# A four-layer gated transformer kernel: rotation of the first attention by a partition shuffle, keys of two batches side by side

## The diff under test

In the first attention the swapped weights and their projections are gone. VectorE reads a projection twice, multiplies it by (shuffled) sines and by cosines, and then swaps neighbouring partitions of the first product with a shuffle; GpSimd adds as before. The softmax of the first attention takes the form that the fourth had: VectorE computes the negated maximum, and ScalarE takes four exponentials per group, one per head, with that maximum as bias and with the sum of each head as a second output. Keys of the first and the second attention are projected for two batches in one matmul of 154 columns, for a quarter of the heads at a time; the first two such fills stand ahead of all others. The tile for the second pair of batches shares its memory with the expert weights of the third layer, which load after the second attention. The hardware loops of all attentions are unrolled, and the copy of the context that they needed is gone.

```diff
 PROJECTIONS = {
-    0: [("q", 0), ("qs", 0), ("k", 0), ("ks", 0), ("q", 1), ("qs", 1), ("k", 1), ("ks", 1), ("v", 0), ("v", 1)],
+    0: [("q", 0), ("k", 0), ("q", 1), ("k", 1), ("v", 0), ("v", 1)],
     1: [("q", 0), ("k", 0), ("q", 1), ("k", 1), ("v", 0), ("v", 1)],
     3: [("qk", 0), ("v", 0)],
...
-SPREAD = {0: (3, 3, 2, 2), 1: (2, 1, 1, 2), 3: (1, 0, 0, 1)}
+SPREAD = {0: (2, 1, 1, 2), 1: (2, 1, 1, 2), 3: (1, 0, 0, 1)}
 HIDDEN_BLOCKS = {0: 2, 1: 2, 2: 4, 3: 4}
 SHARED = 0
+PARTNERS = [p ^ 1 for p in range(32)]
...
         qT = [sb(f"qT{j}", [128, 8, S]) for j in range(2)]
-        kM = [sb(f"kM{j}", [128, H, K]) for j in range(2)]
+        spare = sb("spare", [128, 2 * H * K])
+        pairs = [sb("pairs", [128, 2, H, K])[:, :, :, :], spare[:, :].rearrange("p (b h k) -> p b h k", b=2, h=H)]
...
-        cb = [sb(f"cb{j}", [D, K]) for j in range(2)]
...
         row = {n: 2 * 128 * HIDDEN_BLOCKS[n] + HIDDEN_BLOCKS[n] if n else 2 * D for n in range(4)}
-        we = {n: [sb(f"we{n}{j}", [128, row[n]]) for j in range(2)] for n in range(3)}
+        we = {n: [sb(f"we{n}{j}", [128, row[n]]) for j in range(2)] for n in range(2)}
+        we[2] = [spare[:, row[2] * j:row[2] * (j + 1)] for j in range(2)]
...
         want("w0q", w["L0q"][:, :], A["L0_xattn_Wq"])
-        want("w0qs", w["L0qs"][:, :], A["L0_xattn_Wq_swapped"])
         want("cos", cos[:, :], A["rope_cos"])
         want("cos", sin[:, :], A["rope_sin"])
         want("w0k", w["L0k"][:, :], A["L0_xattn_Wk"])
-        want("w0ks", w["L0ks"][:, :], A["L0_xattn_Wk_swapped"])
         want("w0v", w["L0v"][:, :], A["L0_xattn_Wv"])
         want("mask", maskI[:, :, :], A["mask_BxSxS2_ik0"].rearrange("b q k -> q b k"))
...
                     after(sp, attn[1].use("Y", 0, B - 1))
+                    for j in range(2):
+                        for name, columns in EXPERT_PARTS[2].items():
+                            sp.dma_start(we[2][j][:, columns], A["L2_experts"][j][:, columns]).then_inc(sem(f"ld_{name}_2{j}"), 16)
...
+                extra(s, NG - 1)
+
+            for f in m.ahead:
+                project(-1, 1, f)
             for f in range(len(m.fills)):
                 project(0, 0, f)
             begun()
-            for s in (0, 1):
+            for s in range(B + 1):
                 step(s, s % 2)
-            with eng.Fori(1, B // 2 - 1) as i:
-                for j in range(2):
-                    step(2 * i + j, j)
-            for s in range(B - 2, B + 1):
-                step(s, s % 2)
+
...
                 elif kind == "qk":
-                    nc.tensor.matmul(bank[:, 0:S], w["L3q"][:, :], xb, start=True, stop=True)
-                    last = nc.tensor.matmul(bank[:, S:S + K], w["L3k"][:, :], cxb, start=True, stop=True)
-                else:
-                    rhs, width = (xb, S) if kind[0] == "q" else (cxb, K)
+                    nc.tensor.matmul(bank[:, 0:S], w["L3q"][:, :], xnT[:, b, :], start=True, stop=True)
+                    last = nc.tensor.matmul(bank[:, S:S + K], w["L3k"][:, :], cxT[:, b, :], start=True, stop=True)
+                elif kind[0] == "q":
                     for i in range(4):
                         o = part * 512 + i * 128
-                        last = nc.tensor.matmul(bank[:, i * width:(i + 1) * width], w[f"L{n}{kind}"][:, o:o + 128], rhs,
+                        last = nc.tensor.matmul(bank[:, i * S:(i + 1) * S], w[f"L{n}{kind}"][:, o:o + 128], xnT[:, b, :],
                                                 start=True, stop=True)
+                else:
+                    pair, heads = key_slot(b, part)
+                    for i in range(2):
+                        o = 64 * (heads + 2 * i)
+                        last = nc.tensor.matmul(bank[:, 2 * i * K:2 * (i + 1) * K], w[f"L{n}{kind}"][:, o:o + 128],
+                                                cxT[:, 2 * pair:2 * pair + 2, :], start=True, stop=True)
...
@@ -745,16 +756,16 @@
 
                             projected(pe, b, False)
                             if n == 0:
-                                pe.wait_ge(sem("roped"), 6 * b + 6)
+                                pe.wait_ge(sem("roped"), roped_to(b, 3 if b < B - 1 else 2))
                             elif n == 1:
-                                pe.wait_ge(sem("k_low"), 2 * b + 2)
+                                pe.wait_ge(sem("k_low"), 2 * min(b + 2, B))
                             else:
                                 pe.wait_ge(sem("k_spread"), b + 1)
                         if m.wide:
                             for i in range(2):
                                 h = G * g + 2 * i
                                 last = nc.tensor.matmul(bank[:, 2 * i * K:2 * (i + 1) * K], qT[j][:, h // 2, :],
-                                                        kM[j][:, h:h + 2, :], start=True, stop=True)
+                                                        pairs[b // 2 % 2][:, b % 2, h:h + 2, :], start=True, stop=True)
...
                 kind, part = m.fills[f]
                 use = m.use("F", f, b)
-                if f == 0 and not isinstance(b, int):
-
-
-
-                    for k in m.PROJECTED:
-                        v.wait_ge(filled[k], m.before(k, b - 1))
-                    v.tensor_scalar(cb[j][:, :], one(cxT, b), 1.0, None, ALU.mult).then_inc(sem(f"cb{n}"), 1)
                 if n == 0 and kind != "v":
-                    is_k, is_swapped = kind[0] == "k", kind.endswith("s")
+                    is_k = kind == "k"
                     pair, width = 2 * part + is_k, K if is_k else S
-                    if not is_swapped:
-
-                        done = 6 * b + {0: -2, 1: 0, 2: 1, 3: 3}[pair]
-                        if positive(done):
-                            v.wait_ge(sem("roped"), done)
+                    owner = (b, pair - 2) if pair >= 2 else (b - 1, pair + 2)
+                    if owner[0] >= (-1 if is_k else 0):
+                        v.wait_ge(sem("roped"), roped_to(*owner))
+                    bank = read(v, use)[:, 0:4 * width].rearrange("p (n t) -> p n t", n=4)
+                    across, along = rope[pair % 2][:, 1, :, 0:width], rope[pair % 2][:, 0, :, 0:width]
+                    for to, table, done in ((across, sin, sem("crossed")), (along, cos, taken[use[0]])):
+                        v.scalar_tensor_tensor(to, bank, 1.0 if is_k else m.scale, table[:, 0:width].unsqueeze(1).to_broadcast([128, 4, width]),
+                                               ALU.mult, ALU.mult).then_inc(done, 1)
+                    v.wait_ge(sem("crossed"), turned_to(b, pair))
+                    v.stream_shuffle(across, across, PARTNERS).then_inc(sem("turned"), 1)
+                if n == 1 and kind == "k":
+
                     bank = read(v, use)
-                    table = (sin if is_swapped else cos)[:, 0:width].unsqueeze(1).to_broadcast([128, 4, width])
-                    v.tensor_tensor(rope[pair % 2][:, int(is_swapped), :, 0:width],
-                                    bank[:, 0:4 * width].rearrange("p (n t) -> p n t", n=4), table, ALU.mult)\
-                     .then_inc(taken[use[0]], 1)
-                if n == 1 and kind == "k":
-
-                    bank = read(v, use)
+                    pair, heads = key_slot(b, part)
                     for e, done in ((0, sem("k_low")), (1, taken[use[0]])):
                         p_ = slice(64 * e, 64 * e + 64)
-                        v.tensor_copy(kM[j][p_, 8 * part + e:8 * part + 8:2, :],
-                                      bank[p_, 0:4 * K].rearrange("p (n t) -> p n t", n=4)).then_inc(done, 1)
+                        v.tensor_copy(pairs[pair % 2][p_, :, heads + e:heads + 4:2, :],
...
                     if m.masked:
                         bias = (bias0 if n == 0 else bias3)[:, bass.ds(b, 1), :].to_broadcast([S, G, K])
                         v.tensor_tensor(group, raw, bias, ALU.add).then_inc(taken[use[0]], 1)
                         raw = group
-                    if n == 3:
+                    if m.masked:
                         if weights:
                             invert(*before)
                         after(v, use)
...
                     if weights:
                         invert(*before)
                     v.wait_ge(sem(f"max{n}"), NG * b + (g + 1))
                     v.tensor_tensor(group, raw, mx[:, g, :].unsqueeze(2).to_broadcast([S, G, K]), ALU.subtract)\
-                     .then_inc(sem(f"shifted{n}") if m.masked else taken[use[0]], 1)
+                     .then_inc(taken[use[0]], 1)
...
-                if kind == "X" and n == 3:
+                if kind == "X" and m.masked:
                     a.wait_ge(sem(f"max{n}"), NG * b + (g + 1))
                     for i in range(G):
                         last = nc.scalar.activation(pr[:, g, i, :], sc[:, g, i, :], ACT.Exp, bias=mx[:, g, i:i + 1],
                                                     accum_out=total[:, g, i:i + 1])
                     last.then_inc(sem(f"probs{n}"), 1)
...
```

(73 more changed lines are left out.)

28 lines of the change are left out of this document (7 added, 21 removed).

## What the kernel has to compute

```python
def rope(x):
    ...
    x1, x2 = (x[..., 0::2], x[..., 1::2])
    out_even = x1 * cos - x2 * sin
    out_odd = x1 * sin + x2 * cos
    return jnp.stack([out_even, out_odd], axis=-1).reshape(x.shape)
...
Q = (q @ Wq).reshape(b, ql, N_HEAD, QK_DIM)      # 16 heads of 64
K = (k @ Wk).reshape(b, kl, N_HEAD, QK_DIM)
V = (v @ Wv).reshape(b, kl, N_HEAD, V_DIM)
Q, K = (rope(Q), rope(K))
attn = jnp.einsum('bqhd,bkhd->bhqk', Q / scale, K)
attn = jnp.where(mask[:, None, :, :] == 0, -INF, attn)
attn = jax.nn.softmax(attn, axis=-1)
out = jnp.einsum('bhqk,bkhd->bqhd', attn, V).reshape(b, ql, N_HEAD * V_DIM)
return out @ Wo
```

## The kernel as it stood

| | us |
|---|---|
| time, median of 3 runs (lowest, highest) | 737.39 (734.07, 739.23) |
| the profiled execution: its own time | 735.91 |
| its span | 734.2 |
| TensorE busy (PE), 4639 matmul records | 638.8 (87%) |
| VectorE busy (DVE) | 414.8 (57%) |
| ScalarE busy (ACT) | 299.9 (41%) |
| GpSimd busy (POOL) | 166.5 (23%) |
| mean granted TensorE clock, share of full | 0.908 |
| DMA, 34.55 MB | 47 GB/s over the span |

### Profiler output for the unedited kernel

One profiled execution on the slowest core, in us unless ns is written; L12 is line 12 of the kernel. 1 busy time (PEld: TensorE's weight loads), 2 busy tenths in 40 slices (PEclk: granted clock), 3 DMA queues, 4 the chain that ended last, 5 costly groups with the idle time before them and its releaser, 6 DMA issues.

```text
span 734.2 us, 14055 instructions
## 1 busy us (share of the span) xinstructions
PE 638.8 (87%) x4639; PEld 540.0 (74%) x4639; DVE 414.8 (57%) x1311; ACT 299.9 (41%) x818; POOL 166.5 (23%) x211
## 2 busy tenths in 40 slices
PE   5999999969979999986999888999998787876296
PEld 4788888757967788765898667899987454555286
DVE  4877777764667566785434646211134577686232
ACT  1243333332034545433443011544442688871164
POOL 5533333310030000122120303121201312224234
PEclk9999999998999999978899756899999698986599
DMA  8500000003149800000114000010100000000462
GB/s 269 137 2 1 1 0 0 2 20 103 37 99 218 169 1 0 1 0 1 26 41 159 15 1 0 7 53 29 57 15 0 1 2 0 1 1 22 123 185 84
DMA packets 33688, 34.55 MB, mean 47 GB/s; under 512 B 8160, under 2 KB 26972, under 8 KB 33637
## 3 DMA queue, kind: packets, MB, share of 16 engines
q1 hardware_dynamic: 31301, 30.22, 15.7%
q10 hardware_dynamic: 1472, 2.10, 0.9%
q0 software_dynamic: 864, 1.59, 0.6%
HBM read 23.59 MB, written 10.76 MB: 47 GB/s over the span
## 4 chain that ended last, share of the span: by engine, by line
PE 68%; DVE 14%; ACT 6%; issue 4%; DMA 4%; POOL 2%; SPq 1%; ACTq 1%; POOLq 0%; DVEq 0%
PE bank L1231 15%; PE bank L709 10%; PE bank L720 6%; PE bank L756 5%; PE bank L771 4%; PE bank L764 4%; PE bank L700 3%; PE bank L1211 3%; PE bank L1213 3%; PE bank L1212 3%; ACT pr L961 3%; DVE xn L536 2%; DVE pr L861 2%; DVE stats L514 2%; PE bank L650 1%
## 5 line engine op out<-in xcount | busy, mean ns | idle before, releaser
L1231 PEld LDWEIGHTS bank<-we,hT 128*128 128x128 f32 x1024 | 121.1, 194 | 3.2 <-DMA we<-in_L_experts 0.7
L1231 PE MATMUL bank<-we,hT 128*128 128x128 f32 x1024 | 121.5, 278 | 0.5 <-DMA we<-in_L_experts 0.5
L1389 DVE SCALAR_TENSOR_TENSOR x<-bank,r_cb,x 128x128 f32<-128x128 f32 x192 | 54.1, 344 | 117.8 <-PE bank L1231 117.6
L529 POOL TENSOR_TENSOR rstd<-ve,exponent 128x1 f32<-128x1 f32 (+1 forms) x56 | 34.6, 618 | 296.6 <-DVE ve L519 296.6
L1298 ACT ACTIVATE hT<-bank,we 128x512 f32<-128x512 f32 x96 | 64.5, 688 | 81.1 <-PE bank L1213 81.0
L974 ACT ACTIVATE pT<-bank 77x512 f32<-77x512 f32 x96 | 56.4, 588 | 79.3 <-PE bank L764 79.0
L764 PE MATMUL bank<-ident,pr 128*77 128x128 f32 x384 | 61.9, 286 | 15.3 <-DVE pr L861 15.2
L764 PEld LDWEIGHTS bank<-ident,pr 128*77 128x77 f32 x384 | 47.8, 156 | 30.9 <-issue 20.2
L756 PE MATMUL bank<-kM,qT 128*128 128x154 f32 x256 | 49.8, 318 | 7.1 <-DVE sc L893 6.0
L861 DVE TENSOR_TENSOR pr<-pr,rc 128x308 f32<-128x308 f32 x96 | 52.8, 550 | 0.1
L756 PEld LDWEIGHTS bank<-kM,qT 128*128 128x128 f32 x256 | 37.3, 196 | 13.9 <-DVE sc L893 7.6
(11 more groups left out here) (258 smaller groups left out, 1224.4 us busy)
## 6 DMA issues: line engine op xcount, KB each, us to landing
sent<-far SPq DMA_DIRECT2D x1, 8514.0 KB, 42.5
we<-in_L_experts SPq DMA_DIRECT2D x16, 256.0 KB, 2.7
hT<-in_L_experts SPq DMA_DIRECT2D x15, 256.0 KB, 3.0
we<-in_L_experts SPq DMA_DIRECT2D x24, 128.0 KB, 2.1
wide_weights<-in_L_experts SPq DMA_DIRECT2D x1, 2048.0 KB, 7.7
kM<-sent SPq DMA_DIRECT2D x8, 129.0 KB, 3.0
wide_weights<-in_L_xattn_w_kv ACTq DMA_DIRECT2D x2, 512.0 KB, 6.7
qT<-sent SPq DMA_DIRECT2D x6, 129.0 KB, 2.5
```

The source lines that it names most:

```text
L1231: last = nc.tensor.matmul(bank[:, t * D:(t + 1) * D], h[:, nb, t * S:(t + 1) * S], we[n][j][:, offset + nb * D:offset + (nb + 1) * D], sta ...
```

## Forecast, written ahead of the run

The prediction took TensorE to bound the first attention, at 17.51 us per batch. It took 3.5 x 8 = 28 us off there and 4 to 5 us off the second attention: 737.4 - 32 = 705 us, range 695 to 721.

## On the chip

Run time went down by 3.5%.

The changed kernel takes 708.9 us (median of 4 runs, 706.92 to 711.86) against 736.14 us (734.07 to 739.23): a ratio of 0.9649, 95% interval 0.9613 to 0.9686, or 27 us less. The profiled execution took 711.86 us (span 710.1 us, mean granted clock 0.897), the slowest of the four; the quickest two had a clock of 0.906 and 0.908.

A forecast was written before the change was run, and what follows sets the result against it.

The forecast's parts named there:

- TensorE's list: First attention, TensorE's work per batch: 3.56 us of swapped fills and 0.7 us of key fills go, leaving 13.25 us.
- VectorE stays under TensorE: First attention: VectorE sheds 4.3 us of sums and subtractions, gains 2.3 us of shuffles, some 11.6 us per batch.
- 0.75 us of waits: First attention: waits between shuffle, GpSimd's sum and scores, and the start, give part back, making 14 us per batch.
- A gain of 3.5 us times eight: First attention: each of eight batches was to get 3.5 us shorter, 28 us in all.
- the four key fills ahead of the first scores: Start of the first attention: four key fills precede the first scores and give back part of the gain.
- The second attention: Only the key part is saved there, 8 x 0.7 = 5.8 us, of which 4 to 5 us were counted.
- The other side: First attention: a shuffle costs 2.3 us, VectorE needs 18.5 us per batch, about 742 us; slower by over 1%: 0.04.

## Afterwards

### Why the prediction was right, and where it was not

Forecast: 705 us, as 32 us less: 28 us in the first attention and 4 us in the second. Measured: 708.9 us, 27 us less. That TensorE's list gets shorter and that VectorE must be relieved with it was right; that the time came so near is in part luck. In the profiled executions (24.1 us apart) the first attention gave 17.4 us and the second, with the way into it, took 2.8 us, so these two gave 14.6 of the 32 us. Another 9.5 us came from places that the forecast did not name: 6.3 us in the fourth attention and 3.9 us between the second and the fourth, less 0.7 us at the end. The rest of the difference is that the profiled execution of the changed kernel was the slowest of four.

**Main cause.** The first attention got shorter by 3.12 us a batch, from 17.51 to 14.39 us, because TensorE no longer computes the swapped projections and VectorE was relieved of a subtraction and a sum per group at the same time. Neither half does it alone: with the old softmax put back into the changed kernel a batch took 17.7 us (16.6 us where TensorE had its full clock) and the kernel 730.2 us, and with the new softmax alone in the old kernel 17.51 us and 732.8 us.

**TensorE's list: right.** The forecast took off four fills of 0.89 us and 0.36 us for each of two key fills, which leaves 13.25 us. A key fill of double width took the 0.53 us that it had been given. With the shuffles left out TensorE was busy 53.56 of 53.75 us and a batch took 13.44 us.

**The step that failed: that VectorE stays under TensorE.** The forecast put VectorE at 11.6 us a batch and added 0.75 us of waits to TensorE's list, for 14 us. In the changed kernel VectorE's row sets the batch: for three of four groups its own instructions and the short waits between them fill 8.2 us, and later it waits up to 1.7 us for the output projection. What was mis-sized: it is busy 12.5 us a batch (49.95 us in 57.55 us, four batches); the shuffle takes 619 ns, not 575 ns; and the division averages 695 ns where it took 470 ns before, since it now meets GpSimd's sums. Before, the subtraction met them (478 to 779 ns); the forecast took it off and put at nothing that the division would take its place. With two of these sums held back a batch took 13.99 us and the kernel 705.6 us; with the shuffles left out, 13.44 us and 701.0 us. A busy sum under the bound of another engine doesn't show that the engine has room, if its work falls into a part of the batch.

**A gain of 3.5 us times eight: wrong.** Only seven batches are prepared while another one runs, and the last of them runs with no successor's fills. Of the seven distances from one output projection to the next, the first four shrank by 3.12 us each, and the last three by 4.1, 1.6 and 0.5 us, 18.7 us in all. The first batch's projections come at the start, and the first scores came 3.0 us later than before (26.45 instead of 23.45 us). The forecast had named the four key fills ahead of the first scores, but had put them into 0.75 us of waits per batch. From 14.52 us on the chain of waits of the changed kernel goes through GpSimd's sums, with VectorE's products and shuffles between them: eight key sums of 0.84 us stand before the scores instead of four. TensorE, busy 1.52 of the 5 us from 20 us on, was then granted half its clock from 25 to 30 us, and the first scores took 1.37 instead of 0.78 us. The first output projection came 1.3 us later. So the first attention gave 17.4 us up to its last output projection, not 28 us.

**The second attention: the batch right, the total and the way in missed.** A batch takes 13.86 instead of 14.51 us, 0.65 us less where 0.7 us had been forecast. Four such distances make 2.6 us; the last three together give nothing, as one of them grew from 17.41 to 19.04 us. And from the first matmul of the experts ahead of this attention to its first output projection, 66.8 us pass instead of 60.9 us. Before the change TensorE had the full clock there throughout. In the profiled execution of the changed kernel it had the lower level, half, for 13.7 us of this way, 10.3 of them from 192 to 202 us, after 2.07 us of work in the 5 us before. Three other kernels with the new key fills took 63.0 us with 3.4 us at half clock, three without them 60.9 us with none. So 3.8 of the 5.9 us go with the clock; in the other 2.1 us the new fills and 3.4 us at half clock come together, and no run separates them. The four runs, at 707 us with a mean clock of 0.907 and at 711 us with 0.899, show that the clock differs from run to run.

**Not forecast at all: 6.3 us in the fourth attention.** The change only unrolls its loop. Before, a multiplication on GpSimd (the spreading of the keys) started 0.11 to 0.49 us ahead of VectorE's division in four batches, and the division took 2.1 to 2.5 us instead of 0.47 us. In the changed kernel they start within 0.04 us of each other, and VectorE's division passes. Unrolling alone does not assure this: the old kernel with only its loops unrolled took 729.6 us, but two of its divisions still took 2.6 us, and the fourth attention took 73.7 us. In the old kernel, with that multiplication made to wait for the division and loops kept, the fourth attention took 67.7 us between its first and last output projection instead of 73.8 us, as it does after the change (67.5 us).

**The other side** had a shuffle at 2.3 us; at 0.51 and 0.72 us this way was not near.

**Not forecast either: 3.9 us between the second and the fourth attention.** They go with the granted clock. This way took 256.5 us in the kernel before, with 71.7 us at half clock, and 252.6 us in the changed kernel, with 61.4 us at half clock. Six other kernels fall in line: 255.0 us with 68.3 us, 254.9 and 254.2 us with 64.9 us, and 252.6 to 253.0 us with 61.4 us. One of the last group loads the experts' weights as the old kernel does (253.0 us), so the later load of the third layer's weights is not needed for this gain. What makes the time at half clock differ stays open.

### What to carry to other kernels

When work leaves the engine that sets the time, write down the next engine's row in order, over the part of the batch into which its work falls, and not its busy sum: here 12.5 us of work on VectorE, less than the 13.44 us on TensorE, still set a batch of 14.39 us. When an operation goes that used to meet another engine's, ask which one will meet it next. Count what is pipelined at the ends apart: the fills of the first batch come with nothing beside them. Where GpSimd and VectorE both read their operands from SBUF at one time, look at which starts first; one wait on the engine that has time to spare took 6 us off a stage of 73.8 us in the old kernel.

### What the runs showed of the hardware

In these runs a VectorE operation with two inputs in SBUF and a GpSimd operation that reads SBUF kept each other out. Behind a multiplication of 128x1232 on GpSimd (2.26 us), a division of 128x308 took 2.49 us instead of 0.47 us; when the division came through first, GpSimd's operation took 2.62 us. The reductions with one input, 0.47 us, never grew. The Trainium skill, page "SBUF — State Buffer", section "Who interferes with whom", says that a VectorE instruction with two SBUF inputs contends with a GpSimd instruction that reads SBUF, that the ports they share are an exclusive lock, and that the order of issue decides who blocks. The trace agrees where the starts are 0.1 us or more apart. With GpSimd 0.02 us ahead in the records, VectorE passed five times in the changed kernel, and three times out of five in the old kernel with only its loops unrolled; over all eight kernels it passed 25 times and was held up twice. At this distance the recorded starts do not tell who goes first.

Four exponentials with their sums are eight instructions of ScalarE a group, 4 x 348 and 4 x 187 ns. They overlap: ScalarE starts a head every 0.35 us, so a group takes 1.4 us in place of the 0.46 us of one exponential over all four heads.
